# Triangle stage: one normalisation of the first image on another engine, and four buffers while the last image leaves

### Which function is being tuned?

```python
def _gn(v, G=32, eps=1e-5):                      # per image and group of 4 channels
    ...
    return ((g - m) / jnp.sqrt(s + eps)).reshape(v.shape)

def _L1_conv_ref(x, Wa1, ba1, Wa2, ba2, Wb1, bb1, Wb2, bb2, ln2_g, ln2_b, Wg, bg, Wz, bz):
    ...
    a = jax.nn.sigmoid((x @ Wa1 + ba1) * (x @ Wa2 + ba2))
    b = jax.nn.sigmoid((x @ Wb1 + bb1) * (x @ Wb2 + bb2))
    ...
    g = jax.nn.sigmoid(x @ Wg + bg)
    z = jnp.einsum('bikc,bkjc->bijc', a, b)
    return g * (_ln(z, ln2_g, ln2_b) @ Wz + bz)

x = x + _L1_conv_ref(_gn(x), ...)
```

### What was edited?

For the first image, VectorE makes the fp32 `xn` (new `first_norm`, four `tensor_scalar` per group ahead of the group's other work); ScalarE makes only `xh`. For the last image's output, residual and output get four buffers each: `xin` and `xr` hold the residuals, and `xo` and a part of `xh`, read as fp32, hold the outputs. The first loads of residuals are issued ahead of the last stores of the image before, and each later one right behind the store four buffers earlier. GpSimd waits for the store and the statistics only where it uses a buffer again, and VectorE takes the statistics of a tile right after the add of the next one, as before. The loops of these parts are written out instead of looping.

```diff
--- before.py
+++ after.py
@@ -1012,6 +1012,16 @@
 
         NB = NL // 2
         PAIRS = B * NL
+        ENDS = 4
+        spare = xh[:, 0:4 * PT * TILE].bitcast(F32)
+        end_xr = [xin[:, 0, :], xin[:, 1, :], xr[:, 0, :], xr[:, 1, :]]
+        end_xo = [xo[:, 0, :], xo[:, 1, :], spare[:, 0:PT * TILE], spare[:, PT * TILE:2 * PT * TILE]]
+        end_in = [n.sem(f"end_in{k}") for k in range(ENDS)]
+        end_stored = [n.sem(f"end_stored{k}") for k in range(ENDS)]
+
+        def end_tile(slots, m, u):
+            return halves_of(slots[m % ENDS])[:, :, u * TILE // 2:(u + 1) * TILE // 2]
+
         with nc.Block() as block:
             @block.sync
             def _(sp):
@@ -1026,6 +1036,12 @@
                     if reused:
                         sp.wait_ge(x2_done, i * (2 * PT) + (k - 1) * PT)
                     sp.dma_start(halves_of(xr[:, k, :]), dram_tiles(x1, i, k)).then_inc(r_in[k], 16)
+
+                def end_tiles(v, m):
+                    return dram_tiles(v, (B - 1) * NB + m // 2, m % 2)
+
+                def load_end(m):
+                    sp.dma_start(halves_of(end_xr[m % ENDS]), end_tiles(x1, m)).then_inc(end_in[m % ENDS], 16)
 
                 def store(i, k):
                     sp.wait_ge(x2_done, i * (2 * PT) + (k + 1) * PT)
@@ -1050,17 +1066,30 @@
                     load(j + (NB + 1), 1)
                     load_r(j, 1)
                     store(j, 0)
-                with sp.Fori(PAIRS // 2 - NB - 1, PAIRS // 2) as j:
-                    load_r(j, 0)
-                    store(j - 1, 1)
-                    load_r(j, 1)
-                    store(j, 0)
-                store(PAIRS // 2 - 1, 1)
+                BEFORE = PAIRS // 2 - NB - 1
+                load_r(BEFORE, 0)
+                store(BEFORE - 1, 1)
+                load_r(BEFORE, 1)
+                sp.wait_ge(hi_done, B * TILES)
+                sp.wait_ge(xn_done, B * TILES)
+                load_end(0)
+                load_end(1)
+                store(BEFORE, 0)
+                load_end(2)
+                store(BEFORE, 1)
+                load_end(3)
+                for m in range(NL):
+                    sp.wait_ge(x2_done, (B - 1) * TILES + (m + 1) * PT)
+                    sp.dma_start(end_tiles(x2, m), halves_of(end_xo[m % ENDS])).then_inc(end_stored[m % ENDS], 16)
+                    if m + ENDS < NL:
+                        load_end(m + ENDS)
                 sp.wait_ge(st_done, B * TILES)
                 sp.dma_start(stats2, st[:, :, :].rearrange("c (b t) s -> c b (t s)", b=B)).then_inc(st_stored, 16)
                 sp.wait_ge(st_stored, 16)
                 for k in range(2):
-                    sp.wait_ge(stored[k], 16 * PAIRS // 2 + 16)
+                    sp.wait_ge(stored[k], 16 * (PAIRS // 2 - NB) + 16)
+                for k in range(ENDS):
+                    sp.wait_ge(end_stored[k], 16 * NL // ENDS)
 
             @block.gpsimd
             def _(pool):
@@ -1073,21 +1102,23 @@
                         nc.gpsimd.tensor_tensor(plane_tile(xl, j, tt), halves_of(xn[:, tt, :]),
                                                 plane_tile(xh, j, tt), ALU.subtract).then_inc(lo_done, 1)
 
-                def gated(i, tt):
-
-                    T = (B - 1) * TILES + (i * (2 * PT) + tt)
-                    k, u = divmod(tt, PT)
-                    pool.wait_ge(lifted, i * (2 * PT) + (tt + 1))
+                def gated(m, u):
+
+                    tile = m * PT + u
+                    pool.wait_ge(lifted, tile + 1)
                     if u == 0:
-                        pool.wait_ge(stored[k], (B - 1) * (16 * NB) + i * 16 + 16)
-
-                    pool.wait_ge(st_done, T - 3)
-                    nc.gpsimd.tensor_tensor(slot_tile(xo, k, u), halves_of(xn[:, tt, :]), plane_tile(gate, i, tt),
-                                            ALU.mult).then_inc(o_done, 1)
-
-                with pool.Fori(0, NB) as i:
-                    for tt in range(2 * PT):
-                        gated(i, tt)
+                        if m < 2:
+                            pool.wait_ge(stored[m], (B - 1) * (16 * NB) + 16)
+                            pool.wait_ge(st_done, (B - 1) * TILES)
+                        elif m >= ENDS:
+                            pool.wait_ge(end_stored[m % ENDS], 16 * (m // ENDS))
+                            pool.wait_ge(st_done, (B - 1) * TILES + (m - ENDS + 1) * PT)
+                    nc.gpsimd.tensor_tensor(end_tile(end_xo, m, u), halves_of(xn[:, tile % (2 * PT), :]),
+                                            plane_tile(gate, m // 2, tile % (2 * PT)), ALU.mult).then_inc(o_done, 1)
+
+                for m in range(NL):
+                    for u in range(PT):
+                        gated(m, u)
 
             @block.tensor
             def _(pe):
@@ -1200,7 +1231,7 @@
 
             @block.scalar
             def _(act):
-                def hi(b, i, k, start=False):
+                def hi(b, i, k, start=False, own=False):
 
                     act.wait_ge(x_in[0], 16)
                     if not start:
@@ -1212,8 +1243,9 @@
                         shift = coef[:, bass.ds(b, 1), 1:2].rearrange("c a s -> c (a s)")
                         nc.scalar.activation(plane_tile(xh, i, k * PT + u), slot_tile(xin, k, u), ACT.Identity,
                                              bias=shift, scale=scale).then_inc(hi_done, 1)
-                        nc.scalar.activation(halves_of(xn[:, k * PT + u, :]), slot_tile(xin, k, u), ACT.Identity,
-                                             bias=shift, scale=scale).then_inc(xn_done, 1)
+                        if not own:
+                            nc.scalar.activation(halves_of(xn[:, k * PT + u, :]), slot_tile(xin, k, u), ACT.Identity,
+                                                 bias=shift, scale=scale).then_inc(xn_done, 1)
 
                 def sig(b, i, k, first):
                     for u in range(PT):
@@ -1243,12 +1275,12 @@
                                          scale=DESCALE * DESCALE).then_inc(ab_done, 1)
 
                 def batch(b, first=False, last=False):
-                    hi(b, 0, 1, start=first)
+                    hi(b, 0, 1, start=first, own=first)
                     sig(b, 0, 0, first)
                     with act.Fori(1, NB) as i:
-                        hi(b, i, 0)
+                        hi(b, i, 0, own=first)
                         sig(b, i - 1, 1, first)
-                        hi(b, i, 1)
+                        hi(b, i, 1, own=first)
                         halve(b * NGR + i - 1)
                         sig(b, i, 0, first)
                         group(b, i - 1)
@@ -1283,7 +1315,7 @@
 
                 act.sem_inc(ab_done, 1)
                 act.sem_inc(al_done, 1)
-                hi(0, 0, 0, start=True)
+                hi(0, 0, 0, start=True, own=True)
                 batch(0, first=True)
                 with act.Fori(1, B - 1) as b:
                     batch(b)
@@ -1409,9 +1441,21 @@
                         nc.vector.scalar_tensor_tensor(znl[:, cols], zps[:, cols], SA, znh[:, cols],
                                                        ALU.mult, ALU.subtract).then_inc(znl_done, 1)
 
+                def first_norm(i, k, start):
+
+                    if not start:
+                        dve.wait_ge(lo_done, i * (2 * PT) + (k - 1) * PT)
+                    dve.wait_ge(x_in[k], i * 16 + 16)
+                    for u in range(PT):
+                        nc.vector.tensor_scalar(halves_of(xn[:, k * PT + u, :]), slot_tile(xin, k, u), coef[:, 0, 0:1],
+                                                coef[:, 0, 1:2], ALU.mult, ALU.add).then_inc(xn_done, 1)
+
                 def batch(b, first=False):
                     def tiles(i, start):
 
+                        if first:
+                            first_norm(i, 0, start)
+                            first_norm(i, 1, start)
                         for tt in range(2 * PT):
                             if not first:
                                 leave(b - 1, i, tt, start)
@@ -1432,15 +1476,28 @@
                 batch(0, True)
                 with dve.Fori(1, B) as b:
                     batch(b)
-                for tt in range(2 * PT):
-                    add(B - 1, 0, tt)
-                    if tt:
-                        stat(B - 1, 0, tt)
-                with dve.Fori(1, NB) as i:
-                    for tt in range(2 * PT):
-                        add(B - 1, i, tt)
-                        stat(B - 1, i, tt)
-                stat(B - 1, NB, 0)
+                def end_add(m, u):
+
+                    if u == 0:
+                        dve.wait_ge(end_in[m % ENDS], 16 * (m // ENDS + 1))
+                    dve.wait_ge(o_done, (B - 1) * TILES + m * PT + u + 1)
+                    nc.vector.scalar_tensor_tensor(end_tile(end_xo, m, u), end_tile(end_xo, m, u), DESCALE,
+                                                   end_tile(end_xr, m, u), ALU.mult, ALU.add).then_inc(x2_done, 1)
+
```

(14 more changed lines are left out.)

### What does the profiler show before the change?

One profiled execution on the slowest core, in us unless ns is written; L12 is line 12 of the kernel. 1 busy time (PEld: TensorE's weight loads), 2 busy tenths in 40 slices (PEclk: granted clock), 3 DMA queues, 4 the chain that ended last, 5 costly groups with the idle time before them and its releaser, 6 DMA issues. The chain is left out here.

```text
span 2902.3 us, 54834 instructions
## 1 busy us (share of the span) xinstructions
PE 2289.7 (79%) x18324; PEld 1595.6 (55%) x18324; DVE 2192.7 (76%) x4132; ACT 1715.9 (59%) x3213; POOL 1188.0 (41%) x1148
## 2 busy tenths in 40 slices
PE   4888877677736766763988888888885999999998
PEld 2444333232324444441776777766774777777776
DVE  7888878566624778876899999999997666666666
ACT  4887877555657766752676666666663333333333
POOL 5586774000033423335422333233321555555555
PEclk9999999799968889885999999999998999999999
DMA  8787744899933756647232233332333323222221
GB/s 296 224 252 217 221 133 123 307 375 357 354 105 103 258 185 220 232 147 247 102 131 106 111 130 130 130 109 110 128 116 114 108 94 108 94 105 98 101 102 51
DMA packets 286230, 481.28 MB, mean 166 GB/s; under 512 B 16434, under 2 KB 150082, under 8 KB 273858
## 3 DMA queue, kind: packets, MB, share of 16 engines
q1 hardware_dynamic: 152626, 412.72, 40.3%
q10 hardware_dynamic: 133520, 67.51, 8.0%
HBM read 292.34 MB, written 168.95 MB: 159 GB/s over the span
## 5 line engine op out<-in xcount | busy, mean ns | idle before, releaser
L1739 POOL TENSOR_TENSOR lstm_xl<-lstm_xn,lstm_xh 128x512 f16<-128x512 f32 x128 | 154.0, 1204 | 503.3 <-ACT lstm_xh L1628 503.3
L1618 ACT ACTIVATE lstm_z<-lstm_z,lstm_bias 128x256 f32<-128x256 f32 x768 | 320.1, 441 | 8.4 <-PE lstm_z L1570 8.4
L1570 PE MATMUL lstm_z<-lstm_hh,lstm_wh 128*128 128x256 f16 x1024 | 240.8, 276 | 104.0 <-DVE lstm_hh L1702 94.5
L569 PE MATMUL dw_gate<-dw_xe,dw_v 128*64 128x512 f16 x768 | 211.0, 413 | 107.0 <-DVE dw_xo L742 49.6
L1564 PE MATMUL lstm_z<-lstm_xh,lstm_wh 128*128 128x256 f16 x1024 | 279.7, 273 | 13.7 <-POOL lstm_xl L1739 13.7
L1564 PE MATMUL lstm_z<-lstm_xl,lstm_wh 128*128 128x256 f16 x1024 | 279.7, 273 | 0.0
L1564 PE MATMUL lstm_z<-lstm_xh,lstm_wl 128*128 128x256 f16 x1024 | 279.7, 273 | 0.0
L1073 POOL TENSOR_TENSOR tri_xl<-tri_xn,tri_xh 128x512 f32 x128 | 156.7, 1224 | 273.8 <-ACT tri_xn L1215 273.7
L1644 ACT ACTIVATE lstm_tanh_c<-lstm_cell_gate 128x256 f32<-128x256 f32 x256 | 106.7, 417 | 255.0 <-DVE lstm_cell_gate L1671 254.8
L1570 PE MATMUL lstm_z<-lstm_hh,lstm_wl 128*128 128x256 f16 x1024 | 238.2, 273 | 0.0
L569 PE MATMUL dw_gate<-dw_xo,dw_v 128*64 128x512 f16 x768 | 211.3, 414 | 0.0
(11 more groups left out here) (293 smaller groups left out, 7818.0 us busy)
## 6 DMA issues: line engine op xcount, KB each, us to landing
dw_xq<-in_x_quads_dram SPq DMA_DIRECT2D x32, 1152.0 KB, 7.6
hf<-dw_bt ACTq DMA_DIRECT2D x64, 512.0 KB, 3.9
mix_hin<-hf SPq DMA_DIRECT2D x64, 512.0 KB, 6.0
mix_xin<-in_x_mix_dram SPq DMA_DIRECT2D x64, 512.0 KB, 7.1
tri_xin<-x SPq DMA_DIRECT2D x64, 512.0 KB, 3.4
tri_xr<-x SPq DMA_DIRECT2D x64, 512.0 KB, 4.2
x<-tri_xo SPq DMA_DIRECT2D x64, 512.0 KB, 3.2
lstm_xin<-x SPq DMA_DIRECT2D x32, 1024.0 KB, 8.8
```

The costliest lines, as they stand in the source:

```text
L569: last = nc.tensor.matmul(ps[u][half, :], v[:, s, wt, u, dc, kern, :], tile[:, s, hl, u, :, :, dc:dc + SK].rearrange("p b r k -> p (b r) k ...
L1570: return nc.tensor.matmul(z[q][r % 2][:, g * N:(g + 1) * N], a[:, GATES + GATE_W[g], :], b[:, q, :], start=False, stop=True, skip_group_ch ...
L1618: return nc.scalar.activation(out, z[q][s][:, g * N:(g + 1) * N], fn, bias=bc[:, GATE_W[g]:GATE_W[g] + 1], scale=DESCALE)
L1739: nc.gpsimd.tensor_tensor(xl[:, k, b, :], xn[:, b, :], xh[:, k, b, :], ALU.subtract).then_inc(xl_done, 1)
```

### What were the times without the change?

| | before |
|---|---|
| time, median of 3 runs | 2898.95 us (2893.39 to 2904.58) |
| time of the profiled execution | 2904.02 us |
| its span | 2902.3 us |
| busy share: TensorE, VectorE, ScalarE, GpSimd | 79%, 76%, 59%, 41% |
| fp32 normalisations (`xn`, line 1215), first and last start | 831.5 and 1250.9 us |
| gate products of the last image (line 1085), first and last start | 1287.2 and 1350.6 us |

### What was predicted before the run?

ScalarE was taken to bound the first image, VectorE's residual wait and its contention with GpSimd the last; nothing runs beside these stretches, so 2899 - 17 - 9 = 2873 us, 8 times in 10 between 2861 and 2888.

### Did it help?

Faster: a run takes 0.83% less time than it did.

The changed kernel takes 2874.45 us (median of six runs, 2872.31 to 2882.95), the kernel before, run again beside it, 2900.59 us (2893.39 to 2905.11). The ratio is 0.9917 with a 95% interval of 0.9897 to 0.9937: 26 us faster.

The account below looks back on a forecast made before the run.

Parts of the forecast that it names:

- 17 us less in the first image: First image: seven to eight groups of four tiles save 2.3 us each, about 17 us.
- 9 us less in the last: Last image: 1.2 us saved in each of 7.5 groups of four tiles, 9 us.
- ScalarE had too much to do: First image: ScalarE, busy 19.94 of 20 us, sets the pace; losing four instructions saves 2.8 us per group, leaving 6.5.
- the four new instructions fit into VectorE's idle time: First image: VectorE, busy 2.82 of 20 us, has room for them, although they slow GpSimd's subtraction; no size given.
- a group then takes 7.0 us: First image: 7.0 us taken instead of 9.29, above TensorE's own 6.6, as its groups are chained through ScalarE and VectorE.
- VectorE's wait for the residual load: Last image: 1.62 us of each 8.4 us group, taken away by four buffers and earlier loads.
- the add and the statistics keep a pace of 1.67 us per tile: Last image: VectorE and GpSimd meet more often, so VectorE's work takes about 1.67 us per tile, 6.7 per group.
- the discount on it: Last image: only 1.2 us per group taken, as VectorE was busy 8.44 of 10 us and transfers took 0.78 of DMA.
- The prediction's way to the other side: VectorE and GpSimd exclude each other: 11.1 us per first-image group, no gain at the end, 2914 us; chance of slower 0.03.

### Why was the prediction right?

The prediction was 2873 us: 17 us less in the first image, 9 us less in the last. Measured were 2874.45 us, with 17.0 and 12.2 us less in those two stretches of the trace. That the total came within 1.5 us is partly luck: the stretches together gained 3 us more than forecast, and the medians of the whole time moved by 26 us where the profiled executions moved by 29.

**Main cause, first image: ScalarE had too much to do.** In the kernel before it was busy 55.45 of 55.80 us over six groups (838.5 to 894.3 us), and a group of four tiles took 9.29 us; with the four fp32 normalisations moved to VectorE it takes 6.94 us, and the stretch 61.8 us instead of 78.8. Moving the normalisation alone, with nothing changed at the end, gave the same stretch, 61.6 us, and a whole time 0.63% shorter. Moving it and leaving ScalarE a useless copy of the same size gave 78.2 us and no gain (ratio 1.000). So the time came from ScalarE, and not from VectorE making its copy earlier.

**That the four new instructions fit into VectorE's idle time was right, more strictly than foreseen.** Beside the subtractions they take 0.90 us each on average, 3.60 us per group, and GpSimd's subtraction grew from 1.16 to 1.25 us. With the normalisation left out on both ScalarE and VectorE the first image still took 62.0 us, so neither VectorE's new work nor GpSimd's longer subtraction is on the path.

**That a group then takes 7.0 us, as TensorE's work is chained through ScalarE and VectorE, was right in size.** TensorE is busy 6.0 and ScalarE 6.4 us of 6.9, and ScalarE waits a few tenths per group for the gate's matmuls. The 6.99 us without any normalisation shows that these two engines, and not VectorE, set the new pace; which link of their chain decides was not separated. The value 7.0 was an estimate above both engines' own work rather than a sum, and TensorE's own work, which it put at 6.6 us, came to 6.0 to 6.2, so its closeness is partly luck.

**Main cause, last image: two round trips of about the same length held the pace, and the change gave both of them four buffers.** The prediction read one of them, VectorE's wait for the residual load, and said that four buffers and earlier loads take it away. That wait was real, but the second trip ended at the same time: GpSimd's product waited until the store of its output buffer had landed (the profile's list puts most of that wait down to the statistics, but they had ended 2.9 us earlier). In the kernel before, a load landed at 1309.28 us, the product for the same add ended at 1309.21, and the add started at 1309.39. So four residual buffers alone took the last image only from 68.7 to 67.2 us (ratio 0.998), and VectorE then waited for GpSimd's product; a stricter wait for the statistics in that kernel may make its gain too small, by an amount that was not measured. Four output buffers alone brought 5.9 us, and the residual's wait stayed, 0.8 us in place of 1.5. Both together brought 12.2 us. The prediction came out on this point because the change, as it was made, also removed the limit that the prediction did not name. A reader who takes the gain from VectorE's waits alone would have credited the residual buffers with nearly all of it.

**That the add and the statistics keep a pace of 1.67 us per tile was exact; the discount on it was the term that was mis-sized.** Four tiles take 6.69 us, and both VectorE and GpSimd are busy 47.00 of 47.00 us. From 8.2 to 8.4 us per four tiles that is 1.5 to 1.7 us, but the prediction took 1.2, since it feared that VectorE's own work and the transfers would limit it; the transfers took 0.87 of the DMA engines, and neither VectorE nor GpSimd waited for one. This is most of the 3 us between 9 and 12.2.

**Why not slower.** The prediction's way to the other side was that VectorE and GpSimd exclude each other throughout, with 1.62 us for each normalisation. They do hinder each other: two of the four normalisations of a group take 1.38 us, beside a subtraction, and the two ahead of them, before and as the first subtraction starts, 0.54 us. In the first image there is room for that, and in the last image it sets the pace of 1.67 us per tile, which is still below the 2.05 to 2.1 us of the kernel before. With the adds left out the product fell from 1.71 to 1.27 us and the last image from 56.5 to 41.8 us.

The Trainium skill says of this, in SBUF — State Buffer, section Who interferes with whom, that a VectorE instruction with two inputs in SBUF contends with a GpSimd instruction that reads SBUF, and one with a single input outside the two-port modes does not. This case agrees on both sides: the add with two inputs takes 1.15 us beside the product and 0.67 us alone (the last add, when GpSimd is done), while the statistics, with one input, take 0.68 us in both.

### What carries over to other kernels?

Where one engine is full in a stretch and another is nearly idle there, moving work between them gains up to the next chain, and the busy times of that stretch alone, not of the whole kernel, say how far. A wait that the profile names is the last of several: before counting on its removal, work out the round trip of every buffer in the loop, since more buffers for one alone gained 1.5 us or 5.9 us here, and for both 12.2. Where an instruction waits for several things, check the name against the times: here the profile named the statistics, which had ended 2.9 us before the wait did, while the store that it was waiting for had landed 0.3 us before. When two engines end up busy without a gap, look at whether each is slow only because of the other: here the floor was 1.67 us per tile for work that takes 1.27 us on the one engine alone.

### What was not expected of the hardware?

TensorE's granted clock in the first image was 0.82 to 0.95 of full speed by group in the kernel before, where TensorE stood waiting until each group's product was made on VectorE (its matmuls waited for that six times, 13.9 us in all), and 1.00 in every steady group after the change, where one such wait of 1.5 us is left: all of it at the upper of the two levels (2.4 GHz), before a mix of that and 1.2 GHz. With ScalarE's useless copy put back it was 0.87 again. So TensorE's own work per group also shrank, from 6.4 to 6.8 us in the five steady groups to 6.0 to 6.2; that is about 0.5 of the 2.35 us that a group gained, and in the run with the useless copy it was ScalarE that was full. In the last image the clock rose too, from 0.66 (1291 to 1353 us) to 0.97 (1275 to 1322 us), but in neither list of waits there do GpSimd or VectorE wait for TensorE or for ScalarE's lift of its result, so the gain of that stretch is not the clock's.

The fp32 normalisation takes ScalarE 0.70 us per tile in a row. On VectorE it takes 0.54 us while GpSimd does nothing and 1.38 us beside the subtraction, although it has only one tensor as its input; whether it runs in one of the two-port modes, no run here shows. Shortest, median and longest of the 32 (in ns):

```profile
L1450 DVE TENSOR_SCALAR tri_xn<-tri_xin,tri_coef x32: 535/644/1384, 829.4 to 881.9; 128x512 f32<-128x512 f32 x32
```
